# Moving four small GpSimd operations one expert later in the expert stage of an attention and mixture-of-experts kernel

## What was changed

On GpSimd, `deviations_after` of the next batch is called after `low_rows` of expert 5 and no longer after that of expert 4. It holds four operations on 128x4 elements, of which one is a power. The work, the operands and the other engines' instructions stay as they are.

```diff
                     low_rows(b, slot, e)
                     if e == 0:
                         gate_weights(b, slot)
-                    if ahead and e == 4:
+                    if ahead and e == 5:
                         deviations_after(b + 1)
                     if ahead and e == 8:
                         gate_exponentials(b + 1)
```

## The program it belongs to

```python
# x: (16, 512, 128) f32
x = x + attention(layernorm(x))          # 16 heads of 8, relative positions on keys and values
xf = layernorm(x).reshape(-1, 128)
# two shared experts
sh = gelu(einsum('nd,sdh->snh', xf, sw1) + sb1[:, None, :])
shared_out = (einsum('snh,shd->nd', sh, sw2) + sb2.sum(0)) / 2
# eight routed experts, the two highest gates of each token
gates = xf @ router_w + router_b
topv, topi = top_k(gates, 2)
comb = einsum('nke,nk->ne', one_hot(topi, 8), softmax(topv))
h = gelu(einsum('nd,edh->enh', xf, w1) + b1[:, None, :])
y = einsum('enh,ehd->end', h, w2) + b2[:, None, :]
x = x + shared_out + einsum('ne,end->nd', comb, y)
```

## Where the time went without the edit

| | |
|---|---|
| median of 3 runs | 2112.74 us (2111.7 to 2114.63) |
| profiled execution, its own time | 2111.7 us |
| its span in the profile | 2109.9 us |
| PE busy | 2055.9 us (97%) |
| PEld busy | 1532.8 us (73%) |
| DVE busy | 1598.0 us (76%) |
| ACT busy | 1513.1 us (72%) |
| POOL busy | 1205.8 us (57%) |

### Profiler output for the unedited kernel

How to read it: one execution, slowest core, us unless ns; L and a number is a source line. 1 busy time by engine, 2 the same in 40 slices (tenths; PEclk the granted TensorE clock), 3 DMA queues, 4 the chain that set the end, 5 groups by cost and what they waited for, 6 DMA issues and landing times.

```text
span 2109.9 us, 88106 instructions
## 1 busy us (share of the span) xinstructions
PE 2055.9 (97%) x37378; PEld 1532.8 (73%) x37378; DVE 1598.0 (76%) x3746; ACT 1513.1 (72%) x3304; POOL 1205.8 (57%) x1271
## 2 busy tenths in 40 slices
PE   3999999999999999999999999999998999999999
PEld 1677777777777777777777777777776777777777
DVE  4887787789778877877897788788875666666665
ACT  3666676767676667667667766667665988898887
POOL 5554445455444634554454446444432888888887
PEclk8999999999999999999999999999999999999999
DMA  5112211221231122112211311222111221222120
GB/s 142 34 54 63 82 47 54 75 67 56 56 86 56 46 67 75 56 48 72 78 56 54 89 47 54 67 65 66 45 56 35 27 30 26 24 25 30 21 29 11
DMA packets 255680, 114.47 MB, mean 54 GB/s; under 512 B 142218, under 2 KB 251156, under 8 KB 255348
## 3 DMA queue, kind: packets, MB, share of 16 engines
q1 hardware_dynamic: 255348, 109.60, 21.3%
HBM read 83.34 MB, written 8.39 MB: 43 GB/s over the span
## 4 chain that ended last, share of the span: by engine, by line
PE 95%; DVE 1%; SPq 1%; POOL 1%; ACT 1%; DMA 1%; issue 0%; DVEq 0%; ACTq 0%; POOLq 0%
PE ps L1312 21%; PE ps L1247 12%; PE ps L1332 10%; PE ps L1342 9%; PE ps L1254 8%; PE ps L1265 7%; PE ps L1506 3%; PE ps L1508 3%; PE ps L1507 3%; PE ps L1488 3%; PE ps L1489 3%; PE ps L1490 3%; PE ps L1350 1%; PE ps L1228 1%; PE ps L1203 1%; PE ps L1223 1%
## 5 line engine op out<-in xcount | busy, mean ns | idle before, releaser
L671 ACT ACTIVATE probs<-ps,neg_max 128x512 f32<-128x512 f32 x1024 | 689.7, 685 | 352.7 <-DVE neg_max L867 352.7
L867 DVE TENSOR_REDUCE neg_max<-ps 128x1 f32<-128x512 f32 x1024 | 635.9, 683 | 151.0 <-PE ps L1254 146.5
L484 POOL TENSOR_TENSOR stat_hi<-q_twice,mask8h 128x1024 f16<-128x1024 f16 x128 | 242.3, 1893 | 657.6 <-PE ps L1254 600.8
L1312 PE MATMUL ps<-const,probs 128*128 128x128 f32 x4096 | 495.7, 274 | 1.1 <-ACT probs L671 0.9
L1312 PEld LDWEIGHTS ps<-const,probs 128*128 128x128 f32 x4096 | 452.4, 141 | 29.5 <-issue 15.6
L872 DVE COPY probs_t<-ps 128x512 f32<-128x512 f32 x512 | 339.8, 684 | 91.3 <-PE ps L1312 88.7
L661 ACT ACTIVATE probs_t<-ps 128x512 f32<-128x512 f32 x512 | 278.5, 595 | 132.9 <-PE ps L1312 130.5
L590 POOL TENSOR_TENSOR probs_t<-probs,probs_t 128x1024 f16<-128x1024 f32 x160 | 338.1, 2135 | 21.6 <-ACT probs_t L746 21.4
L1247 PE MATMUL ps<-keys,stat_hi 128*32 128x512 f16 x4096 | 317.1, 382 | 0.0
L1060 DVE SCALAR_TENSOR_TENSOR keys<-ps,comb,keys 128x128 f32<-128x128 f32 x640 | 179.6, 344 | 143.8 <-PE ps L1508 143.8
L1254 PE MATMUL ps<-rk_split,stat_rel 96*32 96x512 f16 (+2 forms) x4096 | 281.2, 340 | 0.0
(11 more groups left out here) (146 smaller groups left out, 2882.4 us busy)
## 6 DMA issues: line engine op xcount, KB each, us to landing
rv_step<-in_rv_win SPq DMA_DIRECT2D x128, 512.0 KB, 3.9
keys<-keys SPq DMA_DIRECT2D x64, 96.0 KB, 2.7
x_pair<-in_x SPq DMA_DIRECT2D x8, 512.0 KB, 4.5
q_twice<-q_hi SPq DMA_DIRECT2D x32, 128.0 KB, 2.9
q_lo_pair<-q_lo SPq DMA_DIRECT2D x32, 128.0 KB, 2.6
rel_scratch<-rel_t SPq DMA_DIRECT2D x256, 16.0 KB, 3.2
x_pair<-in_x SPq DMA_DIRECT2D x16, 256.0 KB, 3.1
x_pair<-rel_scratch SPq DMA_DIRECT2D x64, 64.0 KB, 3.9
```

The costliest lines, as they stand in the source:

```text
L671: nc.scalar.activation(probs[:, q, :], ps[:, i, :], ACT.Exp, bias=neg_max[:, q:q + 1], accum_out=row_sum[parity][:, s * QUADS + q:s * QUAD ...
L867: nc.vector.tensor_reduce(neg_max[:, q:q + 1], ps[:, i, :], op=ALU.max, axis=AX_X, negate=True).then_inc(max_done, 1)
L1312: last = nc.tensor.transpose(ps[:, bank, rt * P:(rt + 1) * P], probs[:, q, rt * P:(rt + 1) * P], ident)
```

## A guess before measuring

TensorE was taken to bound the expert stage; 15 batches losing 1.05 us each add 16 us to 2112.7, giving 2128.7 us. Predicted 2128.5 us, range 2119 to 2135, slower 0.90.

## Timing with the edit

Run time went up by 0.7%.

| | before | after |
|---|---|---|
| median | 2113.68 us (4 runs, 2111.7 to 2114.76) | 2129.88 us (4 runs, 2127.04 to 2132.2) |
| profiled execution, span | 2109.9 us | 2126.2 us |
| span before the first L1448 | 1613.29 us | 1613.24 us |
| span from the first to the last L1448 | 454.66 us | 470.90 us |

The change makes the kernel slower: the ratio is 1.007, with a 95% interval of 1.0058 to 1.0083. All 17 runs on record of the changed kernel have a median of 2127.62 us (2126.24 to 2133.47), and 18 runs of the kernel before, beside the experiments, one of 2115.58 us, so by these the change costs 12 us. Attention, up to the first transposes of L1448, is as long as before. All of the 16.3 us between the two profiled spans arise in the expert stage. (In the table of slices of the page before, the last eleven of PE read 98999999999 and those of DVE 75666666665.)

A forecast was written before the change was run, and what follows sets the result against it.

The forecast's parts named there:

- TensorE bounds the stage and nothing idle on GpSimd can be won: Expert stage: TensorE's rows have no idle entry; GpSimd's lost 1.95 us idle was off the path, so nothing comes back.
- The small operations end 1.58 us later, ScalarE's normalisation (L723) starts 1.48 us late: GpSimd's small operations end near 1823.95 instead of 1822.37; L723 starts near 1824.05 instead of 1822.57.
- The slack is 0.63 us, the wait 0.85 us: L723 ended 0.63 us before TensorE reached L1448; 1.48 us late less that slack makes TensorE wait 0.85 us.
- 0.2 us more for weight load and pipeline, 1.05 us per batch: At TensorE's L1448, an estimated 0.2 us no longer hidden behind the matmul before; about 1.05 us per batch.
- 15 batches, 16 us: The loss comes once in each batch preparing a following one: 15 x 1.05 = 16 us.
- ScalarE's later work is covered by its slack, since TensorE itself is 1 us later: ScalarE's work after L723 moves back 1.48 us, covered by remaining slack as TensorE is 1 us later.
- The strongest way to no change: Expert 5's conversion starts earlier or ScalarE catches up; 0.63 us slack takes nearly all delay: 2114 us; same 0.08.

## Review

### Why the prediction was right

The prediction was 2128.5 us; 2129.88 us was measured, and the ratio of 1.007 on 2113.68 us is 15 us. The main cause of the slowdown: GpSimd's four small operations, now behind the conversion of expert 5, give the scale and shift of the next batch 1.55 us later; ScalarE's normalisation waits for them and starts 1.4 us later, and TensorE, which reaches the transposes of the normalised rows at a fixed place in its order, stands idle for 0.73 us and loses 0.947 us in a batch. With the place behind expert 5 kept and the small operations' power made a multiplication, 0.82 us shorter, the kernel took 2115.75 us against 2115.58 of the kernel before beside it, ratio 1.000 (0.9991 to 1.001). So lateness is the cost, and not the order.

Point by point:

- *TensorE bounds the stage and nothing idle on GpSimd can be won.* Right. Before, one batch takes TensorE 30.39 us with no idle entry; filling GpSimd's idle 1.95 us per batch brought nothing back.
- *The small operations end 1.58 us later, ScalarE's normalisation (L723) starts 1.48 us late.* Right: 1.55 us later, and 1.39 or 1.48 us late in turn from batch to batch. The conversion of expert 5 waits for ScalarE's rounding and starts 0.07 us behind its end, as the prediction had it.
- *The slack is 0.63 us, the wait 0.85 us.* Right to 0.1 us. Read as the end of the normalisation to the start of the transposes (L1448) it was 0.63; measured by what remains between their starts when TensorE does wait (1.70 of 2.26 us), it was 0.56. The distance from the rounding of expert 5 to the transposes grew by 0.83 or 0.92 us.
- *0.2 us more for weight load and pipeline, 1.05 us per batch.* Too large, and no row of the kernel before gave this term. The loss is 0.947 us, some 0.07 us more than those 0.83 or 0.92 us. The trace counts 0.73 us of it as idle time of the matmuls.
- *15 batches, 16 us.* 15 x 0.947 is 14.2 us. The profiled 16.3 us also hold 2 us in the first batch: a transfer that landed 0.45 us later, and then more than 3 us of TensorE at 1.2 GHz. That term was not in the prediction. In two other kernels of this case a longer wait for the same transfer, 2.36 and 2.48 us, left the clock at its upper level, so it is not put down to the change. The closeness of 2128.5 to 2129.88 us is in part luck: the four runs of the changed kernel behind 2129.88 us lie in two pairs, near 2127 and near 2132 us, and the median of all its 17 runs, 2127.62 us, is only 12 us above the 18 runs of the kernel before. The 14.2 us lie between 12 and 16 us; what makes the one and the other is open.
- *ScalarE's later work is covered by its slack, since TensorE itself is 1 us later.* Right with that condition: no new wait of TensorE appears but that at the transposes. The condition carried it. With the transposes and the gate products placed 1.3 us later in TensorE's order, TensorE no longer waited there, and met the same lateness of 1.4 us at the second matmuls of expert 9: 0.2 to 0.6 us of wait, 0.47 us per batch, 2121.69 us (ratio 1.0029). The later work was not without effect on VectorE either. Its wait for the rows of the next batch (L1023) grew from 23.9 to 45.9 us in all, and through GpSimd's later conversions the variances of the following batch are 0.5 us later (VectorE's addition at L1010 takes 1912 ns instead of 1370 in the median). In the changed kernel that is hidden, since the small operations are held by the conversion and not by the variances. In the old order it is not: with a second power added there, 1.0 us longer, the normalisation came 1.34 us late and the kernel took 2128.07 us, where 6 us above before had been expected.
- *The strongest way to no change was that the slack would take nearly all of it.* It did not, but how near it stood is measured: with the chain 0.82 us shorter TensorE lost 0.12 us per batch, which the medians do not show.

With the small operations one more expert later, behind expert 6, TensorE waited 3.30 us per batch and the kernel took 2185.34 us in one run. The normalisation was then 4.0 us late, and that less the slack of 0.56 us gives 3.45 us, against a loss of 3.51 us in the batches at full clock. The lateness scales as it should, and longer waits bring a second cost, the lower clock.

### What to carry to other kernels

Where each engine runs in order, an operation off the critical path costs nothing until its consumer's place comes; from there on it costs the lateness less the slack, once for every pass. So before moving such an operation behind another, add what now stands ahead of it, from the row that releases it, and compare with the gap between the end of the last link and the start of the bound engine's operation. Then do the same for the next place that hangs on the late work: here a gap of 1.14 us at the second matmuls of expert 9 became a wait when the one at the transposes was taken away. Idle time just ahead of an operation is no licence to put work there: here 1.95 us were free and the work put in ran past them.

### What the runs showed of the hardware

A two-input VectorE addition on 128x512 f32 from SBUF (L1010) took 0.69 us with no GpSimd operation beside it, and 1.10 to 2.57 us beside GpSimd's conversions, in 90 executions over six traces, ending 0.55 us behind the end of a conversion each time. The same size with one input in PSUM (L1008) took 0.69 us beside the same conversions. That couples two engines which share no semaphore there, and made one expectation half of what was measured.

With the small operations behind expert 6, equal waits of TensorE of 3.30 us came with a fall of the clock to 1.2 GHz and a cost of 1.5 to 2.8 us in eight of fourteen batches, and with no loss in the other six. The Trainium skill, in "TensorE: Matmul & The Clock Gate", section "Part 1: The HAM clock gate (the "warmup" mystery)", names two levels, 1.2 and 2.4 GHz; the rows of the windows view agree, with 0.50 and 1.00 and steps between them only where a window holds both. In the same section the Trainium skill calls the cold stretch at the start of one and the same kernel run-variable. Each kernel here has one trace, so no run shows that; the mean granted clock of the 17 runs of the changed kernel lay between 0.989 and 0.993. The waits of 0.67 to 0.95 us in the changed kernel left the clock at 1.00 in all of its full batches.
